# Convolution taps from PSUM with a carried edge, a gapped tile for quantisation limits, and a new order of the queues

## What was changed

- The buffer `xi`, its four copies in each tile and the copy of its halo are gone. The three later taps read the projection in its PSUM bank, tap i writing columns i to 511 of `u`. The bank is free for TensorE after the last tap.
- The first three columns of the second tile of a sequence need the last three columns of the first: ScalarE keeps them (`keep_tail`, 128x3), GpSimd multiplies them by the taps and adds (`carry`, five small instructions), VectorE adds the result (`join_carry`, 128x3).
- The limit of each quantisation block is written to a tile of rows with one column left free after each 2 or 4 (`qlim`). The reciprocal reads it there. The negated scale is made from it by ScalarE (`negate`) instead of by VectorE from the maximum.
- `c0` uses the space of `q0f`. GpSimd's `normalise` waits only for the first rounding of the item before.
- The order of the pieces within a slot is another on every engine, and so are the lags:

| piece | slot lag before | after |
|---|---|---|
| layernorm statistics of a tile (VectorE) | -4 | 0 |
| transpose of x, projection of u columns 0 and 1 | 0 | 2 |
| projection of u columns 2, 3 | 0 | 2, 3 |
| projection of z columns 0, 1, 2, 3 | 1, 1, 3, 3 | 3, 4, 5, 5 |
| third added tap of m = 0, 1, 2, 3 | 1 | 3, 3, 3, 4 |
| decay scans | 3 and 4 | 6 |
| M, y and output projection of a chunk (TensorE) | 4, 5, 5 | 6, 7, 7 |
| quantised x transposed, gate and up, down | 6, 7, 8 | 8, 8 and 9, 10 |
| final addition | 8 | 11 |

```diff
@@ -87,7 +87,7 @@
 Tile = namedtuple("Tile", "n j")
 Piece = namedtuple("Piece", "n")
 
-FIRST_SLOT, LAST_SLOT = -4, 44
+FIRST_SLOT, LAST_SLOT = 0, 52
@@ -174,7 +174,9 @@
         xr = [sb(f"xr{j}", [P, NC, DM]) for j in range(2)]
         xn_hi = sb("xn_hi", [P, KD, TILE], F32R)
         xn_lo = sb("xn_lo", [P, KD, TILE], F32R)
-        xi = sb("xi", [P, ME, TAPS - 1 + TILE])
+        tail = sb("tail", [P, ME, TAPS - 1])
+        carried = sb("carried", [P, ME, TAPS - 1])
+        carry_2 = sb("carry_2", [P, ME, TAPS - 1])
         u = [sb(f"u{j}", [P, ME, TILE]) for j in range(2)]
         win_raw = u[1][:].rearrange("p m n -> p (m n)").rearrange("p (k n) -> p k n", k=KD)
         gz = [sb(f"gz{j}", [P, ME, TILE]) for j in range(2)]
...
@@ -197,6 +198,7 @@
         z_hi = sb("z_hi", [P, TILE])
         qq = sb("qq", [P, NC, YW])
         q0f = sb("q0f", [NS, NC, YW])
+        c0 = q0f[:, :, 0:P]
         q0 = [sb(f"q0{j}", [P, NC, YW], F32R) for j in range(2)]
         u_t = sb("u_t", [P, DI])
         m_t = sb("m_t", [P, YW])
...
@@ -215,7 +217,9 @@
         qabs = {q: sb(f"{q}q_abs", [P, n, BLK]) for q, n in QSH.items()}
         qsum = {q: sb(f"{q}q_sum", [P, n, BLK]) for q, n in QSH.items()}
         qout = {q: sb(f"{q}q_out", [P, n, BLK]) for q, n in QSH.items()}
-        qmax = {q: sb(f"{q}q_max", [P, n]) for q, n in QSH.items()}
+        ROWS = {"x": (9, 2), "h": (11, 4)}
+        qmax = {q: sb(f"{q}q_max", [P, a * b]) for q, (a, b) in ROWS.items()}
+        qlim = {q: sb(f"{q}q_lim", [P, a, b + 1]) for q, (a, b) in ROWS.items()}
         qneg = {q: sb(f"{q}q_neg", [P, n]) for q, n in QSH.items()}
         qinv = {q: sb(f"{q}q_inv", [P, n]) for q, n in QSH.items()}
         xq_hi = sb("xq_hi", [P, KD, P], F32R)
...
@@ -472,6 +476,8 @@
 
             def down(k):
                 pe.wait_ge(*hq_set.done(k.n))
+                if k.n == 0:
+                    pe.wait_ge(*wd_set.done(WH - 1))
                 for i in range(FK):
                     last = pe.matmul(ffn_b[1][:, 0:DM], hq_t[:, i, :], wd_t[:, i, :], start=i == 0, stop=i == FK - 1)
                 last.then_inc(down_ps.sem, 1)
...
             def step(s):
...
-                if (t := tile(s, 1)):
-                    free_t(t.n, xi_set[2], u0_set[2])
...
-                if (t := tile(s, 1)):
-                    free_t(t.n, xi_set[3], u0_set[3])
-                    project(t, ME + 1, 1, False, z_ps[1])
...
-                if (t := tile(s, 0)):
-                    free_t(t.n, xi_set[0], u0_set[0])
-                    project(t, 2, 0, False, x_ps[2])
...
-                if (t := tile(s, 0)):
-                    free_t(t.n, xi_set[1], u0_set[1])
-                    project(t, 3, 1, False, x_ps[3])
...
+                if (t := tile(s, 4)):
+                    free_t(t.n, conv[3])
+                    project(t, ME + 1, 1, False, z_ps[1])
...
+                if (t := tile(s, 3)):
+                    free_t(t.n, conv[1])
+                    project(t, 3, 1, False, x_ps[3])
...
+                if (t := tile(s, 3)):
+                    free_t(t.n, conv[2])
                     project(t, ME + 0, 0, False, z_ps[0])
...
+                if (t := tile(s, 2)):
+                    free_t(t.n, conv[0])
+                    project(t, 2, 0, False, x_ps[2])
...
@@ -619,11 +625,13 @@
                 act.wait_ge(*xt_ps[k].done(t.n))
                 act.activation(xn_hi[:, k, :], proj_b[k][:], ACT.Copy).then_inc(xn_hi_set[k].sem, 1)
 
-            def conv_in(t, m, b):
-                act.wait_ge(*x_ps[m].done(t.n))
-                if t.n:
-                    act.wait_ge(*hist_set.done(t.n - 1))
-                act.activation(xi[:, m, TAPS - 1:], proj_b[b][:], ACT.Copy).then_inc(xi_set[m].sem, 1)
+            def keep_tail(t, m, b):
+
+                if t.j == 0:
+                    act.wait_ge(*x_ps[m].done(t.n))
+                    if t.n:
+                        act.wait_ge(*carry_set.done(t.n // 2 - 1))
+                    act.activation(tail[:, m, :], proj_b[b][:, TILE - (TAPS - 1):], ACT.Copy).then_inc(tail_set[m].sem, 1)
 
             def conv_tap(t, m, b):
                 act.wait_ge(*x_ps[m].done(t.n))
@@ -635,7 +643,10 @@
                                bias=param("conv_b")[:, m:m + 1]).then_inc(u0_set[m].sem, 1)
 
             def silu_u(t, m):
-                act.wait_ge(*conv[m].done(t.n))
+                if t.j:
+                    act.wait_ge(*joined[m].done(t.n // 2))
+                else:
+                    act.wait_ge(*conv[m].done(t.n))
                 act.activation(u[t.j][:, m, :], u[t.j][:, m, :], ACT.Silu).then_inc(u_set[m].sem, 1)
 
             def weigh_u(t, m):
@@ -669,8 +680,8 @@
             def copy_c(t, b):
                 act.wait_ge(*c_ps.done(t.n))
                 if t.n:
-                    act.wait_ge(*q0f_set.done(t.n - 1))
-                act.activation(c0[:], proj_b[b][0:NS, :], ACT.Copy).then_inc(c0_set.sem, 1)
+                    act.wait_ge(*q0_set.done(t.n - 1))
+                act.activation(c0, by_chunk(proj_b[b][0:NS, :]), ACT.Copy).then_inc(c0_set.sem, 1)
 
             def soft_abs(t, b):
                 act.wait_ge(*d_ps.done(t.n))
@@ -732,6 +743,15 @@
                 act.wait_ge(*ht_ps.done(k.n))
                 act.activation(h[0:SROWS, :], tr_b[0][0:SROWS, :], ACT.Copy).then_inc(h_set.sem, 1)
 
+            def negate(q, n):
+
+                act.wait_ge(*q_inv[q].done(n, 1))
+                if n:
+                    act.wait_ge(*q_done[q].done(n - 1))
+                a, b = ROWS[q]
+                act.activation(qneg[q][:].rearrange("p (a b) -> p a b", b=b), qlim[q][:, 0:QSH[q] // b, 0:b], ACT.Copy,
+                               scale=-1.0 / TIE).then_inc(q_neg[q].sem, 1)
+
             def magnitude(q, n):
                 act.wait_ge(*q_norm[q].done(n))
                 if n:
@@ -925,26 +957,24 @@
                 dve.wait_ge(*xn_hi_set[k].done(t.n))
                 dve.tensor_tensor(xn_lo[:, k, :], proj_b[k][:], xn_hi[:, k, :], ALU.subtract).then_inc(xn_lo_set[k].sem, 1)
 
-            def convolve(t, m, i):
-
-                k = TAPS - 1 - i
+            def convolve(t, m, b, i):
+
+                k = m * TAPS + TAPS - 1 - i
                 if i == 1:
-                    dve.wait_ge(*xi_set[m].done(t.n))
                     dve.wait_ge(*u0_set[m].done(t.n))
                 else:
                     dve.wait_ge(*conv[m].done(t.n, i - 1))
-                dve.scalar_tensor_tensor(u[t.j][:, m, :], xi[:, m, k:k + TILE], param("conv_w")[:, m * TAPS + k:m * TAPS + k + 1],
-                                         u[t.j][:, m, :], ALU.mult, ALU.add).then_inc(conv[m].sem, 1)
-
-            def history(t):
-
-                hist = xi[:, :, 0:TAPS - 1]
-                for m in range(ME):
+                dst = u[t.j][:, m, i:]
+                dve.scalar_tensor_tensor(dst, proj_b[b][:, 0:TILE - i], param("conv_w")[:, k:k + 1], dst,
+                                         ALU.mult, ALU.add).then_inc(conv[m].sem, 1)
+
+            def join_carry(t, m):
+
+                if t.j:
                     dve.wait_ge(*conv[m].done(t.n))
-                if t.j == 0:
-                    dve.tensor_copy(hist, xi[:, :, TILE:TILE + TAPS - 1]).then_inc(hist_set.sem, 1)
-                else:
-                    dve.memset(hist, 0.0).then_inc(hist_set.sem, 1)
+                    dve.wait_ge(*carry_set.done(t.n // 2))
+                    dst = u[t.j][:, m, 0:TAPS - 1]
+                    dve.tensor_tensor(dst, dst, carried[:, m, :], ALU.add).then_inc(joined[m].sem, 1)
 
             def bc_rows(t, b):
 
@@ -1004,9 +1034,7 @@
 
                 dve.wait_ge(*qs_scan.done(t.n))
                 dve.wait_ge(*c0_set.done(t.n))
-                if t.n:
-                    dve.wait_ge(*q0_set.done(t.n - 1))
-                dve.tensor_tensor(q0f[:, :, 0:P], by_chunk(qs[0:NS, :]), by_chunk(c0[:]), ALU.mult).then_inc(q0f_set.sem, 1)
+                dve.tensor_tensor(q0f[:, :, 0:P], by_chunk(qs[0:NS, :]), c0, ALU.mult).then_inc(q0f_set.sem, 1)
                 dve.tensor_tensor(q0f[:, :, P:], ident[0:NS, 0:NS].unsqueeze(1).broadcast_to([NS, NC, NS]),
                                   by_chunk(qs[0:NS, :])[:, :, P - 1:].broadcast_to([NS, NC, NS]), ALU.mult).then_inc(q0f_set.sem, 1)
 
...
@@ -1057,16 +1081,18 @@
                 ln_stats(1, k.n, xr[k.j][:, k.c:k.c + 1, :])
 
             def largest(q, n):
-                dve.tensor_reduce(qmax[q][:], qsrc[q][:], AX.X, ALU.max, apply_absolute_value=True).then_inc(q_max[q].sem, 1)
+                dve.tensor_reduce(qmax[q][:, 0:QSH[q]], qsrc[q][:], AX.X, ALU.max, apply_absolute_value=True).then_inc(q_max[q].sem, 1)
 
             def scales(q, n):
                 dve.wait_ge(*q_max[q].done(n))
                 if n:
-                    dve.wait_ge(*q_done[q].done(n - 1))
-                dve.tensor_scalar(qinv[q][:], qmax[q][:], TIE / 6.0, TIE * 1e-12, ALU.mult, ALU.max).then_inc(q_inv[q].sem, 1)
```

(126 more changed lines are left out.)

574 lines of the change are left out of this document (260 added, 314 removed).

## What the kernel has to compute

```python
# x: (4, 1024, 256) float32, D_INNER 512, D_STATE 16, 4 taps, FFN width 704
x = x + attn(layernorm(x)); x = x + ffn(layernorm(x))

def attn(x):
    xi, z = split(x @ W_in.T)                       # 512 + 512 columns
    xc = causal_conv(xi, conv_w) + conv_b           # 4 taps per channel, zeros before position 0
    u = silu(xc)
    B, C = split(u @ W_x.T); delta = softplus(u @ W_dt.T + b_dt)
    dA = exp(-exp(A_log) * delta); dB = delta * B
    h = dA_t * h + u_t * dB_t; y_t = h @ C_t        # scan over 1024 positions
    return ((y + u * D) * silu(z)) @ W_out.T

def quant(x):                                       # blocks of 16
    scale = max(max(abs(block)) / 6, 1e-12)
    return nearest_of(0, .5, 1, 1.5, 2, 3, 4, 6; block / scale) * scale

def ffn(x):
    xq = quant(x)
    h = silu(xq @ quant(w_gate).T) * (xq @ quant(w_up).T)
    return quant(h) @ quant(w_down).T
```

## Where the time went without the edit

| | before |
|---|---|
| median of 3 runs | 604.07 us (603.15 to 604.33) |
| profiled execution, its own time | 603.41 us |
| span of the profiled execution | 601.6 us |
| TensorE busy | 543.7 us, 90% |
| TensorE weight load busy | 448.3 us, 75% |
| VectorE busy | 534.9 us, 89% |
| ScalarE busy | 398.0 us, 66% |
| GpSimd busy | 296.3 us, 49% |
| mean granted TensorE clock | 0.963 |

### Its profile

One profiled execution on the slowest core, in us unless ns is written; L12 is line 12 of the kernel. 1 busy time (PEld: TensorE's weight loads), 2 busy tenths in 40 slices (PEclk: granted clock), 3 DMA queues, 4 the chain that ended last, 5 costly groups with the idle time before them and its releaser, 6 DMA issues.

```text
span 601.6 us, 9896 instructions
## 1 busy us (share of the span) xinstructions
PE 543.7 (90%) x2860; PEld 448.3 (75%) x2860; DVE 534.9 (89%) x1213; ACT 398.0 (66%) x799; POOL 296.3 (49%) x362
## 2 busy tenths in 40 slices
PE   1763688999999999999999999999999999899974
PEld 1522566778888878887888788888888788788763
DVE  5888997999899999999899989999999999887851
ACT  3657668775886668776777678757867487534431
POOL 2354443564456355565465536534555437644430
PEclk9965789999999999999999999999999999999996
DMA  7110110010002000210002000300000000000000
GB/s 281 38 50 18 63 53 1 2 61 19 2 1 89 18 2 2 62 44 2 1 20 79 10 1 1 89 18 19 19 19 19 19 19 19 10 10 17 11 9 17
DMA packets 16229, 18.49 MB, mean 31 GB/s; under 512 B 1584, under 2 KB 15536, under 8 KB 15920
## 3 DMA queue, kind: packets, MB, share of 16 engines
q1 hardware_dynamic: 16176, 17.87, 9.3%
HBM read 13.67 MB, written 4.19 MB: 30 GB/s over the span
## 4 chain that ended last, share of the span: by engine, by line
PE 65%; issue 10%; DVE 10%; POOL 9%; ACT 3%; DMA 1%; SPq 0%; POOLq 0%; DVEq 0%; ACTq 0%
PE ffn L458 14%; PE proj L376 14%; PE ffn L476 10%; PE tr L440 7%; PE y L424 4%; PE proj L385 3%; POOL hq_nrm L1327 2%; PE tr L399 2%; PE tr L465 2%; PE tr L432 2%; DMA hq_src<-in_w_down 1%; POOL hq_out L1336 1%; POOL xq_out L1336 1%; DVE xq_inv L1066 1%; PE tr L408 1%
## 5 line engine op out<-in xcount | busy, mean ns | idle before, releaser
L1336 POOL TENSOR_TENSOR xq_out<-xq_sum,xq_neg 128x256 f32<-128x256 f32 x44 | 38.9, 885 | 131.1 <-DVE xq_sum L1089 115.9
L476 PE MATMUL ffn<-wd_t,hq_t 128*128 128x256 f32 x384 | 90.9, 388 | 1.1 <-ACT hq_t L759 1.1
L1336 POOL TENSOR_TENSOR hq_out<-hq_sum,hq_neg 128x704 f32<-128x704 f32 x34 | 49.5, 1455 | 86.1 <-DVE hq_sum L1089 86.1
L476 PEld LDWEIGHTS ffn<-wd_t,hq_t 128*128 128x128 f32 x384 | 73.1, 195 | 14.3 <-issue 4.9
L936 DVE SCALAR_TENSOR_TENSOR u<-xi,prm,u 128x512 f32<-128x512 f32 x96 | 71.4, 760 | 0.7 <-issue 0.3
L1327 POOL TENSOR_TENSOR hq_nrm<-hq_src,hq_inv 128x704 f32<-128x704 f32 x34 | 53.3, 1569 | 35.9 <-DVE hq_inv L1069 35.9
L751 ACT ACTIVATE sg<-ffn 128x256 f32<-128x256 f32 (+1 forms) x96 | 35.0, 365 | 44.7 <-PE ffn L458 40.9
L458 PE MATMUL ffn<-wgu_hi,xq_hi 128*128 128x512 f32 (+1 forms) x192 | 63.7, 413 | 0.4 <-DVE hq_src L1100 0.4
L440 PE MATMUL tr<-wout_t,yg 128*128 128x256 f32 x256 | 61.6, 384 | 1.6 <-DVE yg L1048 1.6
L376 PE MATMUL proj<-xn_hi,win_hi 128*128 128x512 f32 x128 | 45.5, 438 | 13.7 <-DVE xn_lo L926 9.6
L458 PE MATMUL ffn<-wgu_hi,xq_lo 128*128 128x512 f32 (+1 forms) x192 | 56.6, 376 | 0.0
(11 more groups left out here) (152 smaller groups left out, 1458.9 us busy)
## 6 DMA issues: line engine op xcount, KB each, us to landing
xf<-in_x SPq DMA_DIRECT2D x8, 512.0 KB, 3.6
xr<-in_x SPq DMA_DIRECT2D x32, 128.0 KB, 2.0
out<-xr SPq DMA_DIRECT2D x32, 128.0 KB, 1.7
xq_src<-in_w_gu SPq DMA_DIRECT2D x12, 128.0 KB, 2.1
cst<-in_consts SPq DMA_DIRECT2D x1, 1176.0 KB, 6.1
u<-in_w_in_t SPq DMA_DIRECT2D x1, 1024.0 KB, 8.2
hq_src<-in_w_down SPq DMA_DIRECT2D x2, 352.0 KB, 6.0
wout_t<-in_w_out_t SPq DMA_DIRECT2D x1, 512.0 KB, 9.0
```

The source lines that it names most:

```text
L476: last = pe.matmul(ffn_b[1][:, 0:DM], hq_t[:, i, :], wd_t[:, i, :], start=i == 0, stop=i == FK - 1)
L1336: pool.tensor_tensor(qout[q][:], qsum[q][:], qneg[q][:].unsqueeze(2).broadcast_to([P, QSH[q], BLK]), ALU.mult).then_inc(q_done[q].sem, 1)
```

## On the chip

The edit saved 1.3% of the run time.

| | before | after |
|---|---|---|
| median of 4 runs | 603.81 us (603.15 to 604.33) | 595.95 us (595.07 to 596.19) |
| ratio | | 0.9868, 95% interval 0.9851 to 0.9885 |
| span of the profiled execution | 601.6 us | 594.1 us |
| TensorE busy | 543.7 us | 537.6 us |
| VectorE busy | 534.9 us | 504.3 us |

The kernel became 7.9 us faster, inside the range and on the side that was forecast. First the kernel after, busy time by stretch: us, then busy us and instructions of each engine. It answers to the earlier trace rows.

A forecast was written before the change was run, and what follows sets the result against it. TensorE was taken to set the pace from 105 to 540 us, leaving gains in fill and drain. Sum: 604 minus 5 (fill) minus 1.5 (drain) plus 1 (new waits), about 598.5 us; range 589 to 608.

The forecast's parts named there:

- The step that failed: From 105 to 540 us TensorE, busy 431.25 of 435 us, sets the pace; at most its 3.75 us idle can be won.
- 10 us of VectorE in the fill, 5 on the path: Fill, 15 to 105 us: 12 of 44 limits shorten and negations leave, about 10 us less VectorE, 5 us of gain.
- 1 to 2 us in the drain: Last chunks: a shorter quantisation chain and less queueing cut TensorE's waits, such as 7.8 us on rescaled h, gaining 1 to 2 us.
- 1 us of new waits for held banks: Projection banks, now held until the third tap, cause new waits that cost about 1 us.
- The taps cost about the same from PSUM as from SBUF.: Taps on VectorE: about equal cost, since a 512-wide addition reading PSUM takes 683 ns beside 760 for a tap.
- The strongest way to the other side: Queue order and held banks make TensorE wait about 1.5 us in each of eight tiles, giving 610 us; slower 0.23.

## Afterwards

### Why the prediction was right in number and wrong in its place

**The main cause.** The prediction was 598.5 us, and the change gave 595.95 instead of 603.8 us, 7.9 us less. What carries the gain is that VectorE's short limit instructions (one for each quantised item, it scales the largest value of each block) no longer wait for GpSimd, since the tile that they write has a free column after each 2 or 4. A limit of 16 blocks went from 868 to 173 ns. With the free columns taken out again, so that the limits are slow, and the order of the queues kept, the changed kernel takes 605.8 us, slower than the kernel before; with the gapped tile and the negation on ScalarE put into the kernel before, it takes 598.6 us instead of 603.9. So the gapped limits are worth 9.9 us in the changed kernel, and with the moved negation 5.3 us in the old one. TensorE's clock does not explain this: the mean granted clock was 0.975 in the kernel of 605.8 us, 0.977 in the changed one, and 0.962 in that of 598.6 us, against 0.963 before.

**It acts through VectorE's queue, and in the full stretch at one place of it.** An idle write on VectorE that put its busy time back from 504.3 to 531.6 us brought the changed kernel to 607.3 us; with the slow limits and VectorE busy for 527.5 us it takes 605.8. A longer write (554.3 us busy) gave 627.4 us. The first 7 us of load cost only 0.6 us (511.4 us busy, 596.6 us), the next 20 cost 10.8, the next 23 cost 20.1: VectorE has a few us of slack in the changed kernel and past that almost paces it. In the full stretch (105 to 540 us) it does so in one of the four intervals of each tile, counted from one chunk's final addition to the next. That interval grew from 19.9 to 21.1 us with the slow limits, with VectorE busy for 19.1 and 20.9 us of it, and to 20.5 us (20.3 busy) with the write of 531.6 us; the other three changed by 0.3 us or less. Part of the added time, about 0.8 us in a tile, is not the limit itself but a scan behind it, which meets GpSimd's product once it comes later. GpSimd itself is busy as long with the slow limits as without (273.4 and 274.6 us). That the two totals, 605.8 and 607.3 us, lie so close is in part chance: the write costs 6.5 us ahead of the first final addition and 5.1 us behind it, the slow limits 2.4 and 7.5.

**The step that failed: TensorE sets the pace in the full stretch, so VectorE's time buys nothing there.** The prediction read this from TensorE's 431 of 435 us busy. But the busy share hardly moves while the pace does. In the same 435 us TensorE is busy for 430.5 us with 2387 matmuls in the changed kernel, for 426.8 us with 2330 when the limits are slow, and for 424.0 us with 2278 under the longest idle write: 4.6% fewer matmuls at 1.5% less busy time. From the first final addition to the last 480.8 us pass in the last of these kernels instead of 462.8, 3.9% more. The records of TensorE overlap. In the kernel before the groups list 128 transposes of the quantised h at 278 ns each, 35.6 us, as 19.8 us of busy time; so far as these records show, a matmul that starts a tenth of a microsecond late only shortens the overlap and leaves no idle time. The interval that grew by 1.2 us has just 0.16 us of idle TensorE. The Trainium skill, "Perfetto Trace Analysis", section "Identifying the Most-Contended Engine", states that the busy share of matmuls is not a good measure of how close a kernel is to what TensorE can do; the counts above agree. It names the busy share of weight loads as one of the better measures: here that went from 367.6 us to 358.0 and 350.9 in the same three kernels, down 4.5% where the matmuls fell by 4.6%, so here it followed the pace.

**The term "10 us of VectorE in the fill, 5 on the path".** The prediction took the average limit, 868 ns, for those of the fill. In the kernel before only 7 of the 13 x limits between 15 and 105 us were long, and with the gapped limits in the old order VectorE was busy 6.6 us less there, not 10. None of it reached the path: the first final addition came at 135.9 us, against 135.2 before (in one profiled execution, 1.5 us slower than the median of its kernel). In the new order the gapped limits bring 2.4 us of fill (131.1 to 128.7). Their worth lies behind it: 4.2 us between first and last final addition in the old order (463.8 to 459.6), 7.5 in the new (470.3 to 462.8). The whole change does reach the first final addition 6.5 us earlier, near the 5 us of the term, but 4.1 of these come with the order and the taps. That the sum came within 2.6 us of the measured time is in good part luck: the 5 us stood for the fill, while the limits brought most of their 9.9 us where the prediction allowed nothing, and the order and the taps without them cost 2.0 us (605.8 against 603.8).

**The term "1 to 2 us in the drain".** It rested on TensorE's wait of 7.8 us for the rescaled h at the end. After the change that wait is 7.7 us.

**The term "1 us of new waits for held banks".** It was too small, and something that it did not count went the other way: TensorE waits 4.5 us for the third tap, all in the fill; its 4.8 us of waits for `u` ahead of the B and C projection are gone (0.3 us of idle time left there). The new order and the taps together bring the first final addition forward by 4.1 us even with slow limits (135.2 to 131.1), and lose 6.5 us after it (463.8 to 470.3). The prediction named neither. Beside the gapped limits in the old order (598.6 us) the full change (595.95 us) is 2.7 us better; the intervals of the two ratios, 0.9884 to 0.9940 and 0.9851 to 0.9885, just overlap, so that this rest is not firm.

**"The taps cost about the same from PSUM as from SBUF."** A tap took 760 ns from SBUF in the old order and 726 from PSUM in the new one, as was forecast. Within the new order they are not the same, since it runs GpSimd's long factors beside the taps: with the halo buffer back a tap takes 932 ns on average, GpSimd is busy for 294.9 us instead of 274.6, and the kernel takes 620.7 us. It is not the copies that ScalarE is spared: with all 32 put back and the taps still in PSUM the kernel takes 597.0 us. The new order alone, with halo buffer and slow limits, takes 632.4 us, 28.5 us more than the kernel before. So order and taps belong together: the order without the taps loses, and the taps without the order were not measured.

**The strongest way to the other side**, with a time of 610 us, was TensorE waiting for held banks in each of the eight tiles. Those waits came only in the fill, 4.5 us in all.

What stays open: how much of the 9.9 us is the length of VectorE's queue and how much the place of the delay. The old order with taps from PSUM was not tried, since in the old order TensorE needs the bank for a projection before VectorE comes to the later taps. Nor was the moved negation separated from the gapped limits in the old order.

### What to carry to other kernels

Before calling TensorE the limit, compare how many matmuls it gets done in equal stretches (or the time between the same output instruction of successive chunks), not its busy share: with the slow limits TensorE was busy for 426.8 of 435 us, 98%, and still the kernel lost 9.9 us. Then look for the stretch, here one chunk interval of four, in which another engine is full. Look on VectorE for tiny instructions with a large spread of durations (here 174 to 1269 ns for 16 numbers) and for taps and additions with both inputs in SBUF, and set the timeline of GpSimd beside them; here a destination with a gap, and an operand in PSUM, freed them of each other. When the order of queues is tuned around such a relief, price its parts in the new order too: the gapped limits were worth 5.3 us in the old order, together with the moved negation, and 9.9 us in the new one.

### What the runs showed of the hardware

- A VectorE limit of 16 contiguous numbers took 174 to 1269 ns in the kernel before, and the 37 of 44 that took longer than 0.25 us each ended 0.02 to 0.04 us after a GpSimd instruction that had begun before them; with the destination in rows of 2 and a free column all 44 took 172 to 176 ns.
- A 512-column tap with both inputs in SBUF took 652 to 1764 ns in the new order beside GpSimd; one of 509 to 511 columns with one input in PSUM 646 to 751 ns. GpSimd's 512-column products `z_hi` and `z_lo` went from 1.27 to 1.66 us beside the former. The Trainium skill, "SBUF — State Buffer", section "Who interferes with whom", states that a VectorE instruction with two SBUF inputs contends with GpSimd's reads; the trace agrees.
- A scan of VectorE took 1.27 us when it began ahead of GpSimd's product and 2.09 us when it began 0.28 us behind it; the product took 2.20 us in the first case and 1.29 us in the second.
- A short write placed between two dependent VectorE instructions was free or nearly so: 115 columns (154 ns) after a limit of h left the next instruction where it was (0.57 us from the limit's start, median of 34), 311 columns (318 ns) after a limit of x moved it by 0.15 us.
